# Two-layer graph network in fp32r pairs: row sums for s in one run, W a on VectorE, a new order of the first step, other banks for the last g

**Profiler page.** One profiled execution on the slowest core, in us unless ns is written; L12 is line 12 of the kernel. 1 busy time (PEld: TensorE's weight loads), 2 busy tenths in 40 slices (PEclk: granted clock), 3 DMA queues, 4 the chain that ended last, 5 costly groups with the idle time before them and its releaser, 6 DMA issues.

```text
span 517.7 us, 10072 instructions
## 1 busy us (share of the span) xinstructions
PE 497.3 (96%) x3216; PEld 445.1 (86%) x3216; DVE 409.8 (79%) x1184; ACT 370.9 (72%) x723; POOL 353.3 (68%) x505
## 2 busy tenths in 40 slices
PE   8998999999999999999999999999999999999897
PEld 8896788979889897988989898988989798898776
DVE  6786788878888888888888888888888778766544
ACT  3876687869688686868778686868878696853523
POOL 3565486876959586795959688695958778481804
PEclk9999999999999999999999999999999999999979
DMA  8110002020020202010020202002020101001011
GB/s 287 39 43 0 2 1 81 3 82 0 25 60 1 83 1 81 3 51 32 3 82 1 83 1 81 3 1 83 1 83 1 41 1 40 3 2 42 0 42 41
DMA packets 18590, 19.52 MB, mean 38 GB/s; under 512 B 614, under 2 KB 18026, under 8 KB 18538
## 3 DMA queue, kind: packets, MB, share of 16 engines
q1 hardware_dynamic: 18538, 18.88, 11.5%
HBM read 10.49 MB, written 8.39 MB: 36 GB/s over the span
## 4 chain that ended last, share of the span: by engine, by line
POOL 35%; PE 24%; DVE 17%; ACT 16%; issue 7%; DVEq 0%; POOLq 0%; ACTq 0%
POOL sum_sq L323 10%; POOL rel_lo L312 9%; DVE h_Wa L664 4%; ACT ps_B L430 4%; POOL att L304 4%; POOL rstd L279 4%; DVE rel L728 4%; ACT att L437 3%; DVE y_out L756 3%; PE ps_A L1109 3%; PE ps_A L1110 3%; ACT tT_hi L463 3%; POOL att L308 2%; POOL inv_norm L328 2%; ACT v_hi L468 2%
## 5 line engine op out<-in xcount | busy, mean ns | idle before, releaser
L312 POOL TENSOR_TENSOR rel_lo<-rel,rel_hi 128x512 fp32r<-128x512 f32 x64 | 81.7, 1294 | 37.4 <-ACT rel_hi L472 35.0
L304 POOL TENSOR_SCALAR att<-att,row_inv 128x512 f32<-128x512 f32 x64 | 44.5, 696 | 74.3 <-DVE row_inv L681 74.1
L472 ACT ACTIVATE rel_hi<-rel 128x512 fp32r<-128x512 f32 x64 | 40.2, 629 | 20.4 <-DVE rel L728 19.1
L413 ACT ACTIVATE g<-x1p,bias,rstd 128x256 f32<-128x256 f32 x64 | 35.0, 594 | 23.9 <-POOL bias L282 23.9
L686 DVE TENSOR_TENSOR attT_lo<-ps_A,attT_hi 128x512 fp32r<-128x512 f32 x60 | 40.0, 688 | 14.2 <-ACT attT_hi L444 13.9
L672 DVE CUSTOM_DVE_ANT_0 e<-ps_B,adj_sb 128x512 f32<-128x512 f32 x62 | 42.5, 686 | 9.4 <-ACT ps_B L430 9.3
L437 ACT ACTIVATE att<-e,minus_max 128x512 f32<-128x512 f32 x64 | 45.9, 717 | 1.8 <-DVE minus_max L675 1.8
L664 DVE CUSTOM_DVE_ANT_0 h_Wa<-ps_B,h 128x256 f32<-128x256 f32 x128 | 46.3, 418 | 0.4 <-ACT h L399 0.4
L430 ACT ACTIVATE ps_B<-s_row,s_sb 128x512 f32<-128x512 f32 x62 | 43.2, 696 | 3.2 <-DVE row_max L672 2.7
L279 POOL TENSOR_TENSOR rstd<-small,minus_half 128x2 f32<-128x2 f32 (+1 forms) x50 | 39.6, 791 | 8.4 <-DVE small L648 4.5
L444 ACT ACTIVATE attT_hi<-ps_A 128x512 fp32r<-128x512 f32 x60 | 34.2, 594 | 15.2 <-PE ps_A L988 15.1
(11 more groups left out here) (156 smaller groups left out, 1603.3 us busy)
## 6 DMA issues: line engine op xcount, KB each, us to landing
x_sb<-in_x SPq DMA_DIRECT2D x16, 512.0 KB, 4.7
out<-y_out SPq DMA_DIRECT2D x15, 512.0 KB, 3.2
adj_sb<-in_adj SPq DMA_DIRECT2D x1, 1024.0 KB, 7.3
out<-y_out SPq DMA_DIRECT2D x2, 256.0 KB, 2.2
w_stage<-in_L_gnn_W SPq DMA_DIRECT2D x1, 256.0 KB
w_stage<-in_L_gnn_Wv SPq DMA_DIRECT2D x1, 256.0 KB, 4.5
w_stage<-in_L_gnn_Wq SPq DMA_DIRECT2D x1, 256.0 KB, 8.5
w_stage<-in_L_gnn_Wk SPq DMA_DIRECT2D x1, 256.0 KB, 8.6
```

The source lines that it names most:

```text
L304: pool.tensor_scalar(att[:, t, :], att[:, t, :], row_inv[:, t:t + 1], 1.0, ALU.mult, ALU.mult).then_inc(scaled[t], 1)
L312: pool.tensor_tensor(rel_lo[:, t, :], rel[:, t, :], rel_hi[:, t, :].bitcast(F32), ALU.subtract).then_inc(rel_lo_done[t], 1)
L472: act.activation(rel_hi[:, t, :], rel[:, t, :], ACT.Copy).then_inc(rel_hi_done[t], 1)
```

**Old kernel.**

| | before |
|---|---|
| median of 3 runs | 518.41 us (518.3 to 519.14) |
| the profiled execution | 519.46 us, its span 517.7 us |
| TensorE (PE) busy | 497.3 us, 96% |
| VectorE (DVE) | 409.8 us, 79% |
| ScalarE (ACT) | 370.9 us, 72% |
| GpSimd (POOL) | 353.3 us, 68% |
| granted TensorE clock, mean | 0.993 |
| granted clock, 491 to 494 us / 494 to 498 us / 498 to 500 us | 0.67 / 0.50 / 0.79 |
| TensorE busy, 120 to 240 us (about four steps) | 118.0 us |

**Computes.**

```python
def _L0_gnn_ref(x, W, a, beta, mask):
    h = einsum('bnc,cf->bnf', x, W)
    a1, a2 = a[:F_, 0], a[F_:, 0]
    s1, s2 = einsum('bnf,f->bn', h, a1), einsum('bnf,f->bn', h, a2)
    e = leaky_relu(s1[:, :, None] + s2[:, None, :], 0.2) * mask[None]
    att = softmax(e, axis=2)
    return elu(einsum('bij,bjf->bif', att, h) + beta * h)

def _L1_gnn_ref(n, adjacency, Wq, Wk, Wv):
    q, k, v = n @ Wq.T, n @ Wk.T, n @ Wv.T
    rel = adjacency.T[None] * einsum('bnd,bmd->bnm', q, k)
    rel = rel / norm(rel, axis=2, keepdims=True)
    return einsum('bnm,bmd->bnd', rel, v)

x = x + _L0_gnn_ref(relu(layernorm(x)), W, a, beta, adj)
x = x + _L1_gnn_ref(relu(layernorm(x)), adj, Wq, Wk, Wv)
```

**Modification.** Both halves of `project` stand ahead of `output` in VectorE's step. W a is made by VectorE: a is loaded broadcast to all 128 partitions, and four multiply-and-sum instructions on W give it, without the transposes, the matmuls and the copies; the first graph's s2 sums come before its s1 sums, and `turn_s2` waits only for them. W_hi goes to ScalarE and W_lo to GpSimd. beta is loaded broadcast. The order of the first step changes on all engines: the exponential of y and the first graph's norm stand ahead of the second graph's softmax, and the first graph's rel tiles 1 to 3 are handled earlier. In every step ScalarE takes attT_hi of tile 3 ahead of h0_hi. The last graph's g is turned into ps_C, once elu_x is made, without the wait for the output before, and 16 transposes of the identity into ps_B stand ahead of it. The numbers of such filling transposes at the start change.

```diff
         w_stage = sb("w_stage", [4, CT, C])
-        WT = sb("WT", [CT, C])
-        a_rows = sb("a_rows", [P])
-        a_col = sb("a_col", [2 * CT])
-        beta_row = sb("beta_row", [1])
+        a_rows = sb("a_rows", [2, C])
         Wa = sb("Wa", [CT, 2])
...
+        def gT_ps(b):
+            return ps_C if b.final else ps_D
...
             sp.dma_start(W_in, tiled(W)).then_inc(W_a_in, DMA)
-            sp.dma_start(a_rows[0:2 * CT, :], a.rearrange("(t p) o -> t (p o)", p=P)).then_inc(W_a_in, DMA)
-            sp.dma_start(beta_row[0:1, :], beta.rearrange("(o n) -> o n", o=1)).then_inc(W_a_in, DMA)
+            sp.dma_start(a_rows[:], a.rearrange("(k f) o -> (o k) f", k=2).partition_broadcast(P)).then_inc(W_a_in, DMA)
             load_x(Graph(1))
+            sp.dma_start(beta_sb[:], beta.partition_broadcast(P)).then_inc(beta_in, DMA)
             sp.dma_start(Wv_in, tiled(Wv)).then_inc(Wv_landed, DMA)
...
-                rel_low(2, last)
+                if last.index:
+                    rel_low(2, last)
                 rel_low(3, last)
...
             moments0(g0)
-            moments0(g1, (0,))
             lower_h0(0, g0)
             lower_h0(1, g0)
+            moments0(g1, (0,))
             pool.wait_ge(beta_done, 1)
-            moments0(g1, (1,))
             for t in range(NT):
                 scale_and_add_beta(t, g0)
+            moments0(g1, (1,))
+            pool.wait_ge(W_hi_done, 1)
+            pool.tensor_tensor(W_lo[:], W_in, W_hi[:].bitcast(F32), ALU.subtract).then_inc(W_lo_done, 1)
             lower_h0(0, g1)
 
-            scale_and_add_beta(0, g1)
             moments1(0, g0)
             moments1(1, g0)
-            lower_h0(0, g2)
+            scale_and_add_beta(0, g1)
             scale_and_add_beta(1, g1)
+            lower_h0(0, g2)
             scale_and_add_beta(2, g1)
             rel_low(0, g0)
-            moments0(g3)
             rel_low(1, g0)
+            rel_low(2, g0)
+            moments0(g3)
             scale_and_add_beta(0, g2)
...
                 if t == 0:
+                    act.wait_ge(s_done, b.now)
                     act.wait_ge(s2_copied, b.now)
...
-                act.activation(gT_hi[:, c, :], ps_D[:, c, :], ACT.Copy).then_inc(gT_hi_done[c], 1)
+                act.activation(gT_hi[:, c, :], gT_ps(b)[:, c, :], ACT.Copy).then_inc(gT_hi_done[c], 1)
...
-                upper_rel(2, last)
+                if last.index:
+                    upper_rel(2, last)
                 if last.final:
                     square(0, last)
-                upper_rel(3, last)
+                if last.index:
+                    upper_rel(3, last)
                 if last.final:
                     upper_attT(2, nxt)
+                    upper_attT(3, nxt)
                 if later:
                     upper_h0(1, later)
...
             upper_h0(1, g0)
-            upper_WvT()
+            act.wait_ge(W_a_in, 2 * DMA)
+            act.activation(W_hi[:], W_in, ACT.Copy).then_inc(W_hi_done, 1)
             copy_s2(g0)
             upper_h0(1, g1)
+            upper_WvT()
             upper_mix(0, g0)
             exp_of_y(0, g0)
-            exponent(0, g1)
             exp_of_y(1, g0)
             normalise0(1, g2)
-            scores(1, g1)
             normalise1(0, g0)
-            upper_h0(0, g2)
-            upper_h0(1, g2)
+            scores(1, g1)
             normalise1(1, g0)
-            scores(2, g1)
-            exponent(1, g1)
+            exponent(0, g1)
             upper_gT(0, g0)
             upper_gT(1, g0)
+            scores(2, g1)
+            exponent(1, g1)
+            upper_h0(0, g2)
+            upper_h0(1, g2)
             scores(3, g1)
             scores(0, g2)
-            upper_attT(3, g1)
             upper_rel(1, g0)
+            upper_attT(3, g1)
             scores(1, g2)
             exponent(0, g2)
+            upper_rel(2, g0)
             upper_mix(0, g1)
             upper_mix(1, g1)
+            upper_rel(3, g0)
             scores(3, g2)
...
+            def project_tile(t, k):
+                return dve.tensor_tensor_reduce(h0_Wa[:, k, t, :], Wa_rows[:, k, :], h0[:, t, :], 1.0, 0.0, ALU.mult,
+                                                ALU.add, s_sb[:, t, k:k + 1])
+
             def project(half, b):
                     for k in range(2):
-                        ins = dve.tensor_tensor_reduce(h0_Wa[:, k, t, :], Wa_rows[:, k, :], h0[:, t, :], 1.0, 0.0, ALU.mult, ALU.add,
-                                                       s_sb[:, t, k:k + 1])
+                        ins = project_tile(t, k)
...
-                rel_mask(3, last)
+                if last.index:
+                    rel_mask(3, last)
...
                     project(0, later)
+                    project(1, later)
                 output(0, last)
                     lower_mix(0, nxt)
-                if later:
-                    project(1, later)
-                if nxt:
                     lower_mix(1, nxt)
...
-            dve.wait_ge(consts_made, 3)
-            dve.wait_ge(W_a_in, 3 * DMA)
-            dve.tensor_copy(W_hi[:], W_in).then_inc(W_hi_done, 1)
-            dve.wait_ge(turned, 1)
-            dve.tensor_copy(a_col[:], ps_C[:, 0, 0:2 * CT])
-            dve.tensor_copy(WT[:], ps_A[:, 0, :].rearrange("p (t c) -> p t c", t=CT)).then_inc(turned_copied, 1)
-            dve.tensor_copy(beta_sb[:], ps_C[:, 0, 2 * CT:2 * CT + 1]).then_inc(beta_copied, 1)
-            dve.wait_ge(W_hi_done, 1)
-            dve.tensor_tensor(W_lo[:], W_in, W_hi[:].bitcast(F32), ALU.subtract).then_inc(W_lo_done, 1)
-            dve.wait_ge(Wa_made, 1)
-            dve.tensor_copy(Wa[:], Wa_ps).then_inc(Wa_copied, 1)
-            dve.wait_ge(beta_copied, 1)
+
+            dve.wait_ge(W_a_in, 2 * DMA)
+            for c in range(CT):
+                for k in range(2):
+                    ins = dve.tensor_tensor_reduce(h0_Wa[:, k, c, :], W_in[:, c, :], a_rows[:, k, :], 1.0, 0.0, ALU.mult,
+                                                   ALU.add, Wa[:, c, k:k + 1])
+            ins.then_inc(Wa_made, 1)
+
+            g0, g1, g2, g3 = (Graph(b) for b in range(4))
+
+            dve.wait_ge(Wa_turned, 1)
+            for k, done in ((1, first_s2_done), (0, s_done)):
+                for t in range(NT):
+                    if k == 1 and t % 2 == 0:
+                        dve.wait_ge(h0_done[t // 2], 1)
+                    ins = project_tile(t, k)
+                ins.then_inc(done, 1)
+            dve.wait_ge(consts_made, 2)
+            dve.wait_ge(beta_in, DMA)
             dve.tensor_scalar(beta_ident[:], ident[:], beta_sb[:], None, ALU.mult).then_inc(beta_done, 1)
-            statistics0(Graph(1), (0,))
-            project(0, Graph(0))
-            project(1, Graph(0))
-            lower_WvT()
-            statistics0(Graph(1), (1,))
+            statistics0(g1, (0,))
             dve.wait_ge(adj_in, DMA)
-            g0, g1, g2, g3 = (Graph(b) for b in range(4))
             masked_max(0, g0)
             lower_attT(1, g0)
+            statistics0(g1, (1,))
             project(0, g1)
             lower_mix(1, g0)
+            lower_WvT()
 
-            masked_max(0, g1)
             elu_min(0, g0)
             elu_max(0, g0)
-            invert_sum(0, g1)
             statistics1(0, g0)
             lower_G()
+            masked_max(0, g1)
             masked_max(1, g1)
+            invert_sum(0, g1)
             lower_gT(0, g0)
             lower_gT(1, g0)
-            invert_sum(1, g1)
             masked_max(2, g1)
+            invert_sum(1, g1)
             masked_max(3, g1)
             project(0, g2)
-            invert_sum(3, g1)
             lower_tT(0, g0)
             lower_tT(1, g0)
+            invert_sum(3, g1)
+            project(1, g2)
             lower_v(0, g0)
             lower_attT(0, g1)
-            project(1, g2)
             lower_v(1, g0)
             masked_max(0, g2)
-            statistics0(g3)
             rel_mask(2, g0)
+            statistics0(g3)
             masked_max(1, g2)
             lower_mix(1, g1)
+            rel_mask(3, g0)
             masked_max(3, g2)
...
-            def make_Wa():
-                pe.wait_ge(turned_copied, 1)
-                for c in range(CT):
-                    for t in range(CT):
-                        mm = pe.matmul(Wa_ps[:, c, :], WT[:, t, cols(c)], a_col[:, t:2 * CT:CT], start=t == 0,
-                                       stop=t == CT - 1)
-                mm.then_inc(Wa_made, 1)
-
             def turn_Wa():
-                pe.wait_ge(Wa_copied, 1)
+                pe.wait_ge(Wa_made, 1)
                 for k in range(2):
                 wait(pe, norms_summed, b.index - 2)
-                pe.wait_ge(s_done, b.now)
+                if b.index == 0:
+                    pe.wait_ge(first_s2_done, 1)
+                else:
+                    pe.wait_ge(s_done, b.now)
                 for t in range(NT):
                     pe.wait_ge(G_done, 1)
```

(72 more changed lines are left out.)

**Outcome.** The edit saved 1.6% of the run time.

| | before | after |
|---|---|---|
| median | 518.37 us (518.3 to 519.14, 4 runs) | 510.13 us (510.06 to 511.23, 4 runs) |
| ratio | | 0.9843 (0.9826 to 0.986) |
| the profiled execution | 519.46 us, span 517.7 us | 510.10 us, span 508.3 us |
| TensorE busy | 497.3 us, 96% | 491.9 us, 97% |
| mean granted clock | 0.993 | 0.997 |

The kernel is 8.2 us faster. The marks are the first score of the first graph and, for every graph, ScalarE's tT_hi, which follows product t.

A forecast was written before the change was run, and what follows sets the result against it. The prediction took TensorE to bound the kernel between 60 and 445 us, its one repeated idle time being the wait for row sums. It summed 518.4 - 4.8 - 2.2 - 0.8 - 3.2 = 507.4 us, between 504 and 511.5.

The forecast's parts named there:

- The main gain: Middle steps: TensorE's wait for VectorE's row sums goes, 0.4 us in each of 13 steps, -5.2 us, counted as -4.8.
- the start: Before the first score: multiply-and-sums replace the chain through TensorE, s2 leaves after four sums of eight; -2.2 us.
- the new order of the first step: First step: first graph's g about 1 us sooner, but the second graph's softmax later; -0.8 us.
- The way in which the prediction said that it could go wrong: Late h: sums delay output 1.46 us, turning g waits 0.9 us a step; about 522 us; slower given 0.04.
- the forecast 12.4: Start: the first score of the first graph moves from 14.74 to about 12.4 us.
- The end: Last turn of g to tT_hi: no output wait, starts nearly 1 us earlier, saves 2 to 2.5 more; -3.2 us.

**Why the prediction was right, and where two steps of it were wrong.**

The time was forecast at 507.4 us, between 504 and 511.5, and faster; it was 510.13. The main gain was read rightly, but that the total came so near is in part luck. Two terms came out with the wrong sign: the start (forecast -2.2 us, measured +0.60) and the new order of the first step (forecast -0.8, measured +1.61). They missed by 5.2 us together, and a gain in the middle steps that the sum left out gave 3.2 back. The stretches below are measured between marks: the first score, and each graph's tT_hi, ScalarE's rounding of product t. The 13 steps are those from the second tT_hi to the fifteenth. The profiled run of the kernel before was 1.1 us above its median, so the stretches add up to 9.4 us where the medians differ by 8.2.

**The main cause is TensorE's wait for the row sums in every middle step, and it was named.** TensorE was the bound there, and its only repeated idle time was the turn of s2, 5.8 us in 13 waits for sums that VectorE made behind the output. The prediction took -4.8 us for them. With the sums alone moved ahead of the output in the kernel before, the 13 steps took 380.54 us in place of 385.32, -4.78, and the kernel 512.12 us in place of 518.58. The wait was gone, and no other took its place, since the output still ended before TensorE turned the second half of g (286.16 us and 286.36 for the start of the turn in a middle step). The way in which the prediction said that it could go wrong (the output held back by the sums' full time, near 522 us) did not come about: in that same step the eight sums ran without a pause from 281.76 us on, and the output right behind them. The Trainium skill, in "Perfetto Trace Analysis", section Optimization Strategies, says to optimize those engines that block the critical path so that the matmul engine keeps going; the trace agrees: VectorE did the same work in another order (409.8 us busy before and after), and the middle of the kernel became 4.8 us shorter.

**A second gain in the same steps was overlooked.** The 13 steps became 7.95 us shorter, not 4.8. The other 3.2 us are the new place of attT_hi of tile 3 (the hi half of the turned attention) on ScalarE, now ahead of the hi halves of h: the mix product, which needs it, starts 0.35 us behind the turn of the squares and not 0.66. The prediction left it out of its sum. In the kernel before it would have been worth nothing: with that edit alone the kernel took 518.72 us against 518.58, the mix started sooner, and the wait for the row sums grew from 5.8 to 9.0 us. Only with the sums out of the way does it count: 0.29 us in each of 11 steps (29.29 to 29.00 us), read between the kernel with the sums alone moved and the kernel after. The prediction took TensorE's wait as the whole of what a step could give; a start that came 0.3 us late stood in front of it, and the list of waits did not show it as one.

**The start failed most: the first score, forecast 2.2 us sooner, came 0.60 later.** Counting the instructions was right: four multiply-and-sums at one per 0.35 us, four s2 sums before the s1 sums. What the prediction did not price is what starts them and what follows them. The broadcast a is 256 KB and not 2 KB; it landed 6.3 us after its issue, and VectorE, ready at about 6.9, began at 8.12. So the row sums began at 10.34 us, only 0.18 sooner than before, and the four for s2 were done at 11.80. Wv, behind a in the queue, took 7.7 us to land where it had taken 4.5, and its turn stands ahead of the turn of s2. (That the larger load of a delayed Wv is argued from the order of the queue; no run separates it from the broadcast of beta, which also stands ahead of Wv.) And the transposes and matmuls that left TensorE had also kept it at work. It stood still for 2.61 us; the clock was granted at 0.83 from 10 to 20 us, ten transposes took 2.22 us and the turn of s2 1.06 in place of 0.6. With 20 more transposes in that gap the clock stayed at 1.00 and the first score came at 13.53 us in place of 15.34. Of these 1.8 us 0.5 came from an earlier Wv and 1.3 from the clock: from Wv's turn to the first score it took about 4.3 us in both profiles where the clock fell and 2.9 to 3.0 in all three where it stayed. Even then it came 1.1 us behind the forecast 12.4; what remains are the late a and the late Wv, and no run parts these two. The medians of the two kernels (509.88 us, 508.53 to 511.28, and 510.13, 510.06 to 511.23) do not tell them apart, so this is shown for the trace of the start and not for the whole time.

**The new order of the first step failed too: forecast -0.8 us, measured +0.70 before the first tT_hi and +0.91 behind it.** A gain of the forecast size is there: from the first score to the first tT_hi the order gives 31.22 us in place of 32.05, or -0.83, once the second graph's first norm is left where it was. As made, the change moves that norm's second half behind the first softmax. ScalarE then waits 2.10 us for its bias, attT_hi of tile 3 stands behind it, TensorE waits 1.6 us, and the stretch takes 32.75 us. That is 1.53 us lost. Behind the first tT_hi, rel tile 3 of the first graph was put ahead of the third graph's last score; VectorE then waited 1.39 us for that score, x1p came late and TensorE waited 2.3 us. Putting the tile back made the stretch 39.12 us in place of 40.39, and the kernel took 509.12 us. Before the change it was 39.48, but the row sums alone bring it to 38.88, so the new order costs 1.5 us in it. The prediction named the second graph's softmax as what comes later, and looked at no price for the norm and the rel tile that were pushed about with it.

**The end: forecast -3.2 us, measured -3.59.** The last turn of g started 1.65 us sooner (forecast nearly 1), since it no longer waits for the output before, and from there to the last tT_hi it took 4.50 us in place of 6.44 (forecast 2 to 2.5 less, measured 1.94). The filling transposes are 1.1 us of it: without them, TensorE was idle for 0.81 and 1.09 us, the granted clock went to 0.50 (1.2 GHz), and the stretch from the fifteenth tT_hi to the last took 24.95 us in place of 23.86. The measured -3.59 is itself uncertain by a microsecond: with the end of the kernel before left as it was, that stretch took 27.45, 27.28 and 26.29 us in three profiles; the half clock lasted about 6 us in the first and about 3 in the last.

**What to carry to other kernels.**

Where one engine bounds a step, look at each of its late starts, not only at those that the list of waits puts a name to: the first edit takes the visible wait away, and a second one, worth nothing before, then pays 0.3 us a step. Taking work off TensorE in a start-up chain also takes away what kept its clock up, and a small load turned into a broadcast of 256 KB arrives late itself, with later loads behind it; price both before counting instructions. When an order is changed to bring one chain forward, follow what it overtakes to its next reader: here two moved items cost 1.5 and 1.3 us, more than the 0.8 that the order brought.

**What the hardware showed that was not expected.**

The granted clock fell to half not only behind one long gap (3.23 us near the end of the kernel before, 2.61 us at the start of the kernel after) but also behind two gaps of 0.81 and 1.09 us with 0.41 us of work between them. With gaps of 0.36 and 0.25 us it stayed at 1.00. The length of a gap alone does not settle it: at the start of the kernel without the filling near the end, gaps of 1.72 and 1.05 us, with 0.65 us of work between them, left it at 1.00.

The same start did not run alike in each execution. Its 34 transposes took 5.53 us in the profile of the kernel after and 6.57 in this one:

```profile
1.51 6.57 PE L942 MATMUL ps_A<-ident 128*128 128x128 f32 x34 [1.51 <-POOL ident L264]
9.81 0.65 PE L948 MATMUL ps_B<-ident,Wa 128*128 128x128 f32 x4 [1.72 <-DVE Wa L849]
```

The slower transposes left the shorter gap behind them, 1.72 us and not 2.61, and the clock did not fall. The first score came anywhere from 14.08 to 16.07 us in the four profiles of this start, by the clock and by the landing of Wv. The Trainium skill, in "TensorE: Matmul & The Clock Gate", section What's actually happening, says that the clock has two levels only, 1.2 and 2.4 GHz, and that the looking at activity runs freely and does not begin with the kernel, so that the number of slow matmuls at the start differs from run to run. By that rule, the trace agrees: the difference of 1 us between the two profiles lies in transposes of an identity that wait for nothing, of which 6 or 7 ran in a microsecond until about 5 us in one profile and until about 7 us in the other, and 10 or 11 from then on. The rows give the granted clock as 1.00 throughout these stretches, so there the pace alone shows it.
